# Column pairs for the top-64 searches, and two scaled additions moved from VectorE to ScalarE and GpSimd

### Which function is being tuned?

```python
h = _L0_tok_ref(x)                       # frames @ DCT
h = h + _L0_attn_ref(_layernorm(h), ...) # stage 1: two Mamba scans, forward and backward, projected and normalised
h = h + _L0_ffn_ref(_layernorm(h), ...)  # stage 2: 8 experts, the best 2 of each row, weighted and added
h = h + _L1_attn_ref(_layernorm(h), ...) # stage 3: attention over a window of 8
h = h + _L1_ffn_ref(_layernorm(h), ...)  # stage 4
# in stage 4, for each row:
input_acts = _gelu(x @ input_patterns.T)         # 512, the 64 largest are kept
process_acts = _gelu(input_repr @ process_input_weights.T)  # 256, softmax over the 128 largest
output_acts = _gelu(agg_value @ output_input_weights.T)     # 512, the 64 largest are kept
out = top_o_acts @ output_patterns[top_o_idx]
```

### Which lines change?

The search first splits each list of 512 into 256 pairs, the larger of each in one list and the smaller in another. Eight rounds run over the larger ones and four over the smaller ones; the 64th value is then the largest of 65 minima between the two sorted lists. The scaled additions are taken from VectorE: ScalarE does the 10 scalings of each (128x128, by a factor for each row), in stage 1 from PSUM into `zs4`, in stage 2 in place in `rows`, and GpSimd adds the results in two operations over 128x640 each. Two semaphores are new (`dir_out`, `scaled`; `h3_part` links the two additions of stage 2). All five order strings are new; those of TensorE and ScalarE are left out here.

```diff
@@ -79,11 +79,11 @@
-    o_ps=1, ub=1, r_norm=1, attn_scaled=2, h1_done=1,
+    o_ps=1, ub=3, dir_out=1, r_norm=1, attn_scaled=2, h1_done=1,
-    expert0=96, expert1=96, expert2=80, hid_ps=MT, hid_sb=MT, tile_done=MT, kept=MT, y_out0=80, y_out1=64, moe_done=1,
+    expert0=96, expert1=96, expert2=80, hid_ps=MT, hid_sb=MT, tile_done=MT, kept=MT, y_out0=80, y_out1=64, scaled=1, h3_part=1, moe_done=1,
...
-DVE_ORDER = ("342414424142141142444444444414414444141114111441111111411114111414444444341444414444444344344344342")
-POOL_ORDER = ("21312111313323131")
-SP_ORDER = ("1121111111211224")
+DVE_ORDER = ("44421434224114211444444444444143444441444111131144414434444413111114111111131441444444441444444414")
+POOL_ORDER = ("2132313331112113211")
+SP_ORDER = ("1121212111111124")
...
@@ -418,6 +418,11 @@
             pool.wait_ge(G["var1"].s, G["var1"](b, 2))
             nc.gpsimd.tensor_tensor(rstd[0][:], vare[0][:], mhalf[:], ALU.pow).then_inc(G["rstd1"].s, 1)
             yield
+            pool.wait_ge(G["dir_out"].s, G["dir_out"](b, 1))
+            for d in range(2):
+                pool.wait_ge(G["ub"].s, G["ub"](b, d + 1))
+                nc.gpsimd.tensor_tensor(ub[:], ub[:], zs4[:, d, 0, :].rearrange("p (t d) -> p t d", t=TILES), ALU.add).then_inc(G["ub"].s, 1)
+            yield
             normalized(pool, 0, 3, b, u, ub).then_inc(G["r_norm"].s, 1)
 
             pool.wait_ge(G["r_norm"].s, G["r_norm"](b, 1))
@@ -448,6 +453,14 @@
             for k in range(2 * TILES):
                 nc.gpsimd.indirect_dma_start(rows[:, k, :], None, answers_d, bass.IndirectOffsetOnAxis(ap=slot[:, k:k + 1], axis=0),
                                              bounds_check=MT * P - 1, oob_is_err=False).then_inc(gathered.s, 16)
+            yield
+
+            pool.wait_ge(G["scaled"].s, G["scaled"](b, 1))
+            pool.wait_ge(G["h3_kept"].s, G["h3_kept"](b, 0))
+            pool.wait_ge(G["u4_done"].s, G["u4_done"](b, 0))
+            nc.gpsimd.tensor_tensor(h3[:], h2[:], rows[:, 0:TILES, :], ALU.add).then_inc(G["h3_part"].s, 1)
+            pool.wait_ge(G["h3_part"].s, G["h3_part"](b, 1))
+            nc.gpsimd.tensor_tensor(h3[:], h3[:], rows[:, TILES:, :], ALU.add).then_inc(G["moe_done"].s, 1)
 
         def pool_stage3(pool, b):
             pool.wait_ge(G["u4T_ps"].s, G["u4T_ps"](b, 0))
@@ -873,6 +886,13 @@
                 yield
                 act.wait_ge(G["y_gated"].s, G["y_gated"](b, d + 1))
                 nc.scalar.square(ysq[d], yg[:, 2 * d:2 * d + 2]).then_inc(G["y_sq"].s, 1)
+            yield
+            act.wait_ge(G["o_ps"].s, G["o_ps"](b, 1))
+            act.wait_ge(G["rstd1"].s, G["rstd1"](b, 2))
+            for k in range(2 * TILES):
+                d, t = divmod(k, TILES)
+                last = nc.scalar.activation(zs4[:, d, 0, tok(t)], pS[:, tok(k)], ACT.Copy, scale=rstd[0][:, k:k + 1])
+            last.then_inc(G["dir_out"].s, 1)
 
         def act_stage2(act, b):
             act.wait_ge(G["u2T_ps"].s, G["u2T_ps"](b, 1))
@@ -937,6 +957,11 @@
                     yield from keep(i - 1)
             yield from keep(MT - 1)
             answers(PAIRS - 1)
+            yield
+            act.wait_ge(gathered.s, gathered(b, 160))
+            for k in range(2 * TILES):
+                last = nc.scalar.activation(rows[:, k, :], rows[:, k, :], ACT.Copy, scale=top8[:, k % TILES, k // TILES:k // TILES + 1])
+            last.then_inc(G["scaled"].s, 1)
 
         def act_stage3(act, b):
             for n, (lo, hi) in enumerate(((0, 4 * P), (4 * P, W))):
@@ -1112,14 +1137,7 @@
             dve.wait_ge(G["o_ps"].s, G["o_ps"](b, 1))
             nc.vector.tensor_scalar(vare[0][:], pS[:, 2 * W:2 * W + 10], EPS, None, ALU.add).then_inc(G["var1"].s, 1)
             yield
-            dve.wait_ge(G["ub"].s, G["ub"](b, 1))
-            dve.wait_ge(G["rstd1"].s, G["rstd1"](b, 2))
-
-            for d in range(2):
-                for t in range(TILES):
-                    k = d * TILES + t
-                    last = nc.vector.scalar_tensor_tensor(ub[:, t, :], pS[:, tok(k)], rstd[0][:, k:k + 1], ub[:, t, :], ALU.mult, ALU.add)
-                link(last)
+            dve.wait_ge(G["ub"].s, G["ub"](b, 3))
             moments(link, 0, ub, G["var1"])
             dve.sem_clear(link1)
 
@@ -1168,17 +1186,6 @@
             link(nc.vector.tensor_tensor(lgt[:, 0:2], lgt[:, 4:6], lgt[:, 2].unsqueeze(1).broadcast_to((P, 2, TILES, E)), ALU.mult))
             link(nc.vector.tensor_reduce(slot_f[:], lgt[:, 0:2], AX.X, ALU.add))
             nc.vector.tensor_copy(slot[:], slot_f[:].rearrange("p j t -> p (j t)")).then_inc(G["slots_done"].s, 1)
-            yield
-
-            dve.wait_ge(gathered.s, gathered(b, 160))
-            dve.wait_ge(G["h3_kept"].s, G["h3_kept"](b, 0))
-            dve.wait_ge(G["u4_done"].s, G["u4_done"](b, 0))
-            for t in range(TILES):
-                last = nc.vector.scalar_tensor_tensor(h3[:, t, :], rows[:, t, :], top8[:, t, 0:1], h2[:, t, :], ALU.mult, ALU.add)
-            link(last)
-            for t in range(TILES):
-                last = nc.vector.scalar_tensor_tensor(h3[:, t, :], rows[:, TILES + t, :], top8[:, t, 1:2], h3[:, t, :], ALU.mult, ALU.add)
-            last.then_inc(G["moe_done"].s, 1)
             dve.sem_clear(link2)
 
         def dve_stage3(dve, b):
@@ -1221,16 +1228,29 @@
 
             def take_top(tiles, src, k, work):
 
-                nc.vector.memset(tick[:], 0.0)
+                n = len(tiles)
+                upper = [work[i][:, 0:NI // 2] for i in range(n)]
+                lower = [work[i][:, NI // 2:NI] for i in range(n)]
+                for i, t in enumerate(tiles):
+                    nc.vector.tensor_tensor(lower[i], src[:, t, 0:NI // 2], src[:, t, NI // 2:NI], ALU.min)
+                    link(nc.vector.tensor_tensor(upper[i], src[:, t, 0:NI // 2], src[:, t, NI // 2:NI], ALU.max), n - 1)
+                link(nc.vector.memset(tick[:], 0.0))
                 for r in range(k // 8):
                     if r:
                         yield
-                    now = [src[:, t, :] if r == 0 else work[i] for i, t in enumerate(tiles)]
-                    for i in range(len(tiles)):
-                        link(nc.vector.max(m8[:, i, :], now[i]), len(tiles) - 1)
-                    if r < k // 8 - 1:
-                        for i in range(len(tiles)):
-                            link(nc.vector.match_replace(work[i], m8[:, i, :], now[i], GONE), len(tiles) - 1)
+                    lists = [(upper[i], sorted2[:, i, 1, 8 * r:8 * r + 8], k // 8) for i in range(n)]
+                    if r < k // 16:
+                        lists += [(lower[i], sorted2[:, i, 0, 1 + 8 * r:9 + 8 * r], k // 16) for i in range(n)]
+                    for left, top, rounds in lists:
+                        link(nc.vector.max(top, left), len(lists) - 1)
+                    for left, top, rounds in lists:
+                        if r < rounds - 1:
+                            link(nc.vector.match_replace(left, top, left, GONE), n - 1)
+                link(nc.vector.memset(tick[:], 0.0))
+                h = k // 2
+                either = work[0][:, 0:n * (h + 1)].rearrange("p (t n) -> p t n", t=n)
+                link(nc.vector.tensor_tensor(either, sorted2[:, 0:n, 1, k - 1:h - 2:-1], sorted2[:, 0:n, 0, 0:h + 1], ALU.min))
+                nc.vector.tensor_reduce(m8[:, 0:n, 7], either, AX.X, ALU.max)
 
             def select(tiles, done):
```

More of the change, by code:

```diff
@@ L93 @@
 )
[L97 to L100, removed]
-DVE_ORDER = ("342414424142141142444444444414414444141114111441111111411114111414444444341444414444444344344344342")
-POOL_ORDER = ("21312111313323131")
-SP_ORDER = ("1121111111211224")
+PE_ORDER = ("44444141212121113131113114113414113111111144311122143231142211121421121111241221122111411133121121112132"
+            "2142211231122122131114114141411114113141111141411142121112242241414242212211444443444434")
+ACT_ORDER = ("44441412121143113111111431314121141131111411431111243321224121112112421111112212114322344312214222212222"
+             "4144144441134312412441422242122441214221241241444444344243")
+DVE_ORDER = ("44421434224114211444444444444143444441444111131144414434444413111114111111131441444444441444444414")
+POOL_ORDER = ("2132313331112113211")
+SP_ORDER = ("1121212111111124")
 def merged(order, *stages):
```

### What does the profiler show before the change?

One profiled execution on the slowest core, in us unless ns is written; L12 is line 12 of the kernel. 1 busy time (PEld: TensorE's weight loads), 2 busy tenths in 40 slices (PEclk: granted clock), 3 DMA queues, 4 the chain that ended last, 5 costly groups with the idle time before them and its releaser, 6 DMA issues.

```text
span 8042.4 us, 115198 instructions
## 1 busy us (share of the span) xinstructions
PE 6126.0 (76%) x34088; PEld 4811.3 (60%) x34088; DVE 6747.5 (84%) x21836; ACT 3593.5 (45%) x7726; POOL 2468.3 (31%) x2872
## 2 busy tenths in 40 slices
PE   6777787877787777777777778777778777778643
PEld 5656666656666656666656666666666666666422
DVE  2368889888888888889888889888988888888897
ACT  2344445444445444445444445444445444445321
POOL 2233332233332233332233332323332333332220
PEclk8888898888888888898888899888889888889766
DMA  2322222222222222222222222221222222222200
GB/s 71 112 72 67 67 86 78 66 68 67 67 86 78 66 69 65 66 86 79 65 72 65 66 84 79 72 71 59 66 82 79 75 69 63 64 81 80 68 6 4
DMA packets 342571, 560.36 MB, mean 70 GB/s; under 512 B 33728, under 2 KB 261792, under 8 KB 341664
## 3 DMA queue, kind: packets, MB, share of 16 engines
q10 hardware_dynamic: 152576, 357.68, 14.1%
q1 hardware_dynamic: 168992, 153.83, 7.0%
q0 software_dynamic: 20480, 41.98, 1.8%
HBM read 484.63 MB, written 68.74 MB: 69 GB/s over the span
## 4 chain that ended last, share of the span: by engine, by line
PE 36%; DVE 27%; ACT 15%; issue 10%; POOL 6%; ACTq 4%; DMA 2%; POOLq 0%; DVEq 0%; SPq 0%
DVE m L1230 6%; PE pM L656 6%; PE pS L547 5%; PE pM L667 4%; PE pA L709 4%; DVE work L1233 3%; POOL rows L449 3%; DVE sorted L1260 2%; DVE work L1263 2%; ACT hid L915 2%; DVE a L1233 2%; ACTq L895 2%; PE pS L609 2%; PE pS L601 2%; PE pA L721 2%
## 5 line engine op out<-in xcount | busy, mean ns | idle before, releaser
L1230 DVE MAX8 m<-work 128x8 f32<-128x512 f32 x1792 | 1143.6, 680 | 1.0
L547 PE MATMUL pS<-u_fm,wconv_s 128*128 128x315 f32 x3072 | 1015.0, 485 | 94.1 <-ACT xs L860 87.0
L1233 DVE MATCH_REPLACE8 work<-m,work 128x512 f32<-128x512 f32 x1536 | 1026.6, 676 | 0.0
L656 PE MATMUL pM<-turned,expert 128*128 128x128 f32 x4352 | 675.3, 304 | 409.5 <-ACT turned L928 399.2
L410 POOL TENSOR_TENSOR yg<-xs,zs 128x525 f32<-128x525 f32 (+1 forms) x256 | 195.9, 797 | 2489.8 <-ACT xs L870 2489.8
L656 PEld LDWEIGHTS pM<-turned,expert 128*128 128x128 f32 x4352 | 606.2, 213 | 522.5 <-issue 492.5
L547 PEld LDWEIGHTS pS<-u_fm,wconv_s 128*128 128x128 f32 x3072 | 654.0, 217 | 404.6 <-issue 128.3
L915 ACT ACTIVATE hid<-pM,expert 128x128 f32<-128x128 f32 x2176 | 623.2, 372 | 250.5 <-PE pM L656 249.0
L1230 DVE MAX8 m<-a 128x8 f32<-128x512 f32 x768 | 505.4, 679 | 187.9 <-issue 180.9
L667 PE MATMUL pM<-expert,hid 128*128 128x128 f32 x4352 | 629.1, 292 | 0.0
L1263 DVE MATCH_REPLACE8 work<-sorted,work 128x128 f32<-128x128 f32 x2240 | 591.6, 276 | 0.0
(11 more groups left out here) (255 smaller groups left out, 14526.7 us busy)
## 6 DMA issues: line engine op xcount, KB each, us to landing
expert<-in_experts ACTq DMA_DIRECT2D x544, 578.0 KB, 4.0
ab<-decay_rows SPq DMA_DIRECT2D x384, 230.7 KB
rows<-routed_rows SPq DMA_DIRECT2D x128, 256.0 KB, 3.6
answer_rows<-turned ACTq DMA_DIRECT2D x256, 128.0 KB, 3.9
x_sb<-in_x SPq DMA_DIRECT2D x32, 256.0 KB
out<-hk SPq DMA_DIRECT2D x32, 256.0 KB
routed_rows<-un,slot POOLq DMA_INDIRECT x320, 2.2
rows<-answer_rows,slot POOLq DMA_INDIRECT x320, 2.6
```

What stands on the lines that cost most here:

```text
L547: last = nc.tensor.matmul(pS[:, 512 * (n % 3):512 * (n % 3) + HQ], wt, tap(d, i, half * HQ, HQ), start=(j == 0), stop=(j == len(blocks) - 1))
L656: last = nc.tensor.matmul(pM[:, bank(i) + j * P:bank(i) + (j + 1) * P], w1_of(i, j), turned[:, (i + 2) % 4, 1, :], start=True, stop=True)
L1230: link(nc.vector.max(m8[:, i, :], now[i]), len(tiles) - 1)
L1233: link(nc.vector.match_replace(work[i], m8[:, i, :], now[i], GONE), len(tiles) - 1)
```

### How fast was the old version?

| | |
|---|---|
| median of 3 runs | 8031.15 us (7994.39 to 8032.64) |
| the profiled execution | 8044.3 us, span 8042.4 us, mean granted TensorE clock 0.867 |
| TensorE matmul busy | 6126.0 us (76%) |
| VectorE busy | 6747.5 us (84%), 21836 instructions |
| ScalarE busy | 3593.5 us (45%), 7726 instructions |
| GpSimd busy | 2468.3 us (31%), 2872 instructions |
| chain that ended last, shares | PE 36%, DVE 27%, ACT 15%, issue 10%, POOL 6%, ACTq 4%, DMA 2% |

### Did it help?

New time over old: 0.9564, so faster.

The changed kernel took 7677.74 us (median of 4 runs, 7674.72 to 7679.46) against 8031.9 us: a ratio of 0.9564, 95% interval 0.9529 to 0.9599. It is 354 us faster, where 191 were forecast.

What follows compares the result with a forecast made beforehand. VectorE, busy 211 us per clip, was taken to have the least slack, though not alone. 8031 - 178 (adds) - 35 (waits), with a few of the 3 us per clip kept back, gave about 7840 us, between 7650 and 8080.

Steps and rivals of the forecast that it cites:

- VectorE as the engine with the least slack: Whole loop: VectorE is busy 6747.5 of 8042.4 us, 211 us per clip, so has least slack, but isn't alone.
- The waits: VectorE's 346.1 us idle ahead of line 1177, end of stage 2: a tenth counted as saved, 35 us.
- The pair search "buys almost nothing, 0 to 2 us either way": VectorE's search: 10.7 us a tile before, 10.6 plus some 0.2 after; 0 to 2 us per clip either way.
- The additions "178 us in all, for certain": Scaled adds leaving VectorE: 88.4 + 44.9 us, and the latter again for line 1180's twin, 178 us in all.
- The longer tails of stages 1 and 2 as the way to the other side: Stages 1 and 2: longer add chains all show, 6 us x 32, VectorE's relief becomes waiting; about 8220 us; slower 0.21.

Runs made afterwards that it cites:

- run 709: Not a run's label: 709 counts ScalarE table loads under the new orders, against 789 before; the orders alone took 7811.58 us.

### Why was the prediction right in its direction and wrong in its parts?

**The main cause.** The change took the kernel from 8031.9 to 7677.74 us, and most of that comes from the new orders: they alone, with the old search and the additions on VectorE, took 7811.58 us (ratio 0.9727, 0.9711 to 0.9743), 218 of the 354 us.

ScalarE's table loads are what the gain goes with. Each load takes 1.28 us; these are three of the kernel before's groups of them (count, busy us, mean ns, idle us before):

```profile
L915 ACT ACT_TABLE_LOAD x154 | 197.6, 1283 | 2.8
...
L863 ACT ACT_TABLE_LOAD x118 | 151.4, 1283 | 2.1
L987 ACT ACT_TABLE_LOAD x116 | 148.8, 1283 | 171.3 <-issue 169.7
```

Under the old orders ScalarE changed back and forth between stage 1's Silu and the Gelu of the other stages, and 12.1 us of a 239 us round on the chain that ended last were loads. The new orders run 709 loads instead of 789 and leave 6.1 us of them on that chain; the round fell by 7.2 us. Over the whole execution, loads make up about 378 us of the chain before and 189 with the orders alone: 189 us less, where the time fell by 218. With every Gelu replaced by Silu, which leaves 344 loads in either, the old orders took 7754.28 and the new ones 7744.35 us: where hardly any switch between the stages is left, the orders are worth nothing that can be told. The mean granted TensorE clock was 0.867 before and 0.855 with the orders alone, so the gain isn't the clock's.

That the loads are the whole of it is not shown. With Silu the new orders still take some 45 us more of loads off the chain than the old ones, and the time falls by 10; in each of the six kernels that are faster than the one before, VectorE's waits are 18 to 23 us of a round. It may be that the new orders and the missing loads each bring the waits down to about that, and neither much below.

Fewer loads are only half of it. Eighty loads are 2.5 a round, 3.2 us of ScalarE; 6.0 us left the chain, so at least 2.8 us of that come from where the remaining loads stand. Which share is which was not tried by itself.

The Trainium skill ("ScalarE: Activation LUTs", "What ACT_TABLE_LOAD costs") puts a load at about 1283 ns, which is what every load here took, and a whole switch at 2.66 us with a drain. The trace shows no such drain as idle time: in the changed kernel no group of loads but the single one of the setup has more than 2.3 us ahead of it, all together. The 171.3 us ahead of line 987's loads above are waits of up to 6 us, about one a round, which stay when Silu takes these loads away (178.8 us ahead of that line's ACTIVATE); so the measurement decides. The Trainium skill's rule to batch calls by table set (section "Table sets: the hidden batching unit") fits: with 445 loads fewer, the kernel before was 3.15% faster.

**VectorE as the engine with the least slack: held.** In every kernel but the one with old orders and new work, a round is 205 to 212 us of VectorE and about 18 to 29 us of its waits.

**The waits: the step that failed.** The prediction looked at one wait of VectorE, 346 us for the residual addition at the end of stage 2, and counted a tenth of it, 35 us, for the orders. They were worth 218, and not mainly through that wait: under the new orders alone it still was 277 us, 69 less. Three others shrank (total us, number, longest; the kernel before, then the orders alone, then the kernel before with Silu):

```profile
DVE Xw L1099 <- PE pS L565: 243.6, 96, 14.7
DVE m L1230 <- issue: 180.9, 41, 12.4
DVE work L1252 <- ACT a L987: 161.0, 30, 6.0
```

```profile
DVE Xw L1103 <- PE pS L567: 127.1, 97, 23.5
DVE work L1253 <- ACT a L991: 87.1, 30, 3.7
...
DVE m L1231 <- issue: 32.9, 4, 14.6
```

```profile
DVE m L1230 <- issue: 170.9, 47, 12.4
DVE work L1252 <- ACT a L987: 69.9, 29, 2.7
...
DVE Xw L1099 <- PE pS L565: 61.5, 55, 10.4
```

The waits for the scans' operands, which ScalarE hands on through TensorE (244 to 127 us), and for the input of stage 4's second search, of `process_acts` (161 to 87 us), shrink with Silu as well, to 62 and 70 us. The idle time ahead of line 1230's maxima doesn't. Nearly all of it, 167 of 181 us, lies ahead of stage 4's third search, of `output_acts`, and ends 0.04 us after the Gelu on line 1011 that writes its input. It falls to 33 us with the new orders and stays at 171 with Silu, so this part of the gain is not the loads'. Other waits grew, as the one for ScalarE's `q`, from 29 to 71 us. The prediction never priced the table loads, though 154 + 118 + 116 loads of 1283 ns stood in three of ScalarE's groups, and the chain has entries for them. So the term that failed is the 35 us for the orders: it was sized from this one wait, and the loads were put at nothing.

**The pair search "buys almost nothing, 0 to 2 us either way": wrong on its own, nearly right in company.** With the additions moved as well the pairs were worth 58 us, 1.8 a clip. Put under the new orders alone, the pairs took the kernel from 7811.58 to 7712.11 us, 99 us, and VectorE's busy time from 211.5 to 205.7 us a round. The step summed mean durations, but these instructions overlap. What counts is the time from one start to the next. VectorE's timeline before, and after:

```profile
4100.75 1.88 DVE L1230 MAX8 m<-a 128x8 f32<-128x512 f32 x3
4102.55 0.07 DVE L1233 MATCH_VALUE_LOAD work<-m,a 128x8 f32 x1
4102.61 0.67 DVE L1233 MATCH_REPLACE8 work<-m,a 128x512 f32<-128x512 f32 x1
4103.20 0.08 DVE L1233 MATCH_VALUE_LOAD work<-m,a 128x8 f32 x1
```

```profile
4147.06 0.75 DVE L1245 MAX8 sorted<-work 128x8 f32<-128x256 f32 x2
4147.73 0.41 DVE L1245 MAX8 sorted<-a 128x8 f32<-128x256 f32 x1
4148.06 0.74 DVE L1245 MAX8 sorted<-work 128x8 f32<-128x256 f32 x2
4148.71 0.41 DVE L1245 MAX8 sorted<-a 128x8 f32<-128x256 f32 x1
4149.03 0.07 DVE L1248 MATCH_VALUE_LOAD work<-sorted,work 128x8 f32 x1
4149.09 0.41 DVE L1248 MATCH_REPLACE8 work<-sorted,work 128x256 f32<-128x256 f32 x1
4149.42 0.08 DVE L1248 MATCH_VALUE_LOAD work<-sorted,work 128x8 f32 x1
```

Three maxima over 512 columns fill 1.80 us, 0.60 each; six over 256 fill 1.97 us, 0.33 each. A replacement with its load fills 0.65 and 0.39 us. A tile's search is then 8 x 0.60 + 7 x 0.65 = 9.35 us before, and 12 x 0.33 + 10 x 0.39 + 0.84 for the pairs and about 0.26 for the end = 9.0 us after: some 4 us less for the ten searches of a clip. VectorE's busy time fell by 5.8 us a round, so this count is not quite the whole.

**The additions "178 us in all, for certain": the busy time was right, its worth was not.** 178 us are 5.6 a round, and VectorE's busy time did fall by nearly that when they left under the new orders (211.5 to 206.7 us a round, 4.9 us), but the time by 76 us with the old search, and by 34 with the pairs. With the pairs they are paid for twice: VectorE's minimum and maximum over pairs take turns with GpSimd's additions (1.47 to 1.76 us against 0.42) and grow from 271 to 442 us. The two parts together gave 134 us on top of the orders, where 99 + 76 = 175 would be the sum.

**The longer tails of stages 1 and 2 as the way to the other side.** The prediction priced them at 6 us a round if all of it showed. In the changed kernel VectorE's 346 us of wait at the end of stage 2 are gone, as that addition is GpSimd's, but two other waits stand in their place, for the first search's input and for stage 1's sum:

```profile
DVE work L1235 <- ACT a L1005: 202.9, 32, 14.7
DVE stats L1075 <- POOL ub_t L424: 158.3, 32, 18.5
```

The second is about 5 us a round on average. The kernel still gains, so the tails did not decide. Under the old orders the same new work made the kernel 434 us slower: VectorE's wait at the start of stage 3 grew from 346 to 537 us, and that ahead of the third search from about 170 to 567.

**What was luck.** The forecast of 191 us came as near to 354 as it did because two terms that were too small (waits 35 for 218, search 0 for 99) outweighed one that was too large (additions 178 for 34 to 76). That the time fell inside 7650 to 8080 us is owed to the orders, whose gain the sum held at a sixth of its size: the same work under the old orders took 8464 us.

### What carries over to other kernels?

Where one engine alternates between stages, ask of each of its small fixed costs, such as a table load, how much of it lies on the chain that ended last, not how much there is in all; then try the order of work before cutting the work of the busiest engine. Cost a run of pipelined instructions by the distance between their starts in the timeline, not by their mean duration. Before work moves from VectorE to GpSimd, see which two-input operations of VectorE will run beside it.

### What did the runs show of the hardware that was not expected?

A VectorE operation with two inputs in SBUF (128x256, f32) beside GpSimd additions took 1.47 to 1.76 us instead of 0.42, one GpSimd operation of 1.43 to 1.60 us each time; the maxima with one input were undisturbed (409 to 414 ns with the additions on either engine). The Trainium skill states the same ("SBUF — State Buffer", section "Who interferes with whom"): a VectorE instruction with two SBUF inputs and a GpSimd instruction that reads SBUF share a port, and one waits for the whole of the other. The trace agrees, at 170 us in all.
